# Reordering a state-space stage and moving the second bias of an expert mixture

**Trace summary.** One profiled execution on the slowest core, in us unless ns is written; L12 is line 12 of the kernel. 1 busy time (PEld: TensorE's weight loads), 2 busy tenths in 40 slices (PEclk: granted clock), 3 DMA queues, 4 the chain that ended last, 5 costly groups with the idle time before them and its releaser, 6 DMA issues.

```text
span 2223.2 us, 34366 instructions
## 1 busy us (share of the span) xinstructions
PE 1971.4 (89%) x11629; PEld 1549.7 (70%) x11629; DVE 1085.4 (49%) x2029; ACT 784.4 (35%) x2868; POOL 458.5 (21%) x502
## 2 busy tenths in 40 slices
PE   7999988987979968997999889999879966888997
PEld 6999975545655544665888878889769953555674
DVE  4444545764236755644555544444331135665443
ACT  2222225764136742223555422222223322653221
POOL 0111132132011101111343301111012210111772
PEclk9999998997989988998999999999879986888999
DMA  9000000000020001103000030000045544000333
GB/s 305 1 0 0 0 21 24 1 1 1 0 97 1 1 1 43 40 2 152 1 0 0 0 152 1 0 0 1 22 159 173 187 145 129 1 1 24 98 102 114
DMA packets 38327, 111.39 MB, mean 50 GB/s; under 512 B 7214, under 2 KB 20726, under 8 KB 32118
## 3 DMA queue, kind: packets, MB, share of 16 engines
q1 hardware_dynamic: 31494, 91.54, 12.0%
q0 software_dynamic: 6720, 18.36, 2.6%
HBM read 97.56 MB, written 12.32 MB: 49 GB/s over the span
## 4 chain that ended last, share of the span: by engine, by line
PE 79%; DVE 10%; issue 5%; ACT 4%; POOL 1%; DMA 1%; DVEq 0%; SPq 0%; POOLq 0%; ACTq 0%
PE bank L420 12%; PE bank L477 8%; PE bank L429 5%; PE bank L1430 5%; PE bank L466 4%; PE bank L1583 4%; PE bank L442 4%; PE bank L1594 4%; PE bank L692 3%; PE bank L1930 3%; PE bank L1334 2%; PE bank L1409 2%; PE bank L751 2%; ACT work L876 2%; PE bank L381 2%
## 5 line engine op out<-in xcount | busy, mean ns | idle before, releaser
L420 PE MATMUL bank<-work,arena_a 128*128 128x256 f32 x1024 | 234.6, 383 | 2.4 <-issue 1.8
L374 POOL TENSOR_TENSOR work<-work,small 128x512 f32<-128x512 f32 x98 | 101.9, 1040 | 642.2 <-DVE small L368 642.2
L420 PEld LDWEIGHTS bank<-work,arena_a 128*128 128x128 f32 x1024 | 196.4, 192 | 30.3 <-issue 2.2
L876 ACT ACTIVATE work<-bank,small 128x128 f32<-128x128 f32 x512 | 180.1, 382 | 71.1 <-DVE small L703 71.0
L605 ACT ACTIVATE work<-bank 128x512 f32<-128x512 f32 x96 | 57.3, 597 | 397.1 <-PE bank L466 397.1
L362 ACT ACTIVATE work<-bank,small 128x128 f32<-128x128 f32 x392 | 138.8, 366 | 166.3 <-DVE small L355 166.3
L692 PE MATMUL bank<-ident,work 128*128 128x128 f32 x768 | 111.7, 293 | 31.3 <-ACT work L876 11.5
L703 DVE TENSOR_REDUCE small<-bank 128x8 f32<-128x1024 f32 (+1 forms) x96 | 117.3, 1223 | 38.2 <-PE bank L751 22.7
L692 PEld LDWEIGHTS bank<-ident,work 128*128 128x128 f32 x768 | 91.9, 150 | 55.9 <-issue 22.8
L477 PE MATMUL bank<-arena_a,work 128*128 128x256 f32 x512 | 127.4, 393 | 1.4 <-ACT work L605 1.4
L466 PE MATMUL bank<-work 128*128 128x128 f32 x768 | 106.7, 283 | 17.0 <-issue 14.0
(11 more groups left out here) (353 smaller groups left out, 3862.2 us busy)
## 6 DMA issues: line engine op xcount, KB each, us to landing
arena_a<-in_fc SPq DMA_DIRECT2D x23, 1028.0 KB, 5.0
arena_b<-in_fc SPq DMA_DIRECT2D x8, 1024.0 KB, 13.1
arena_a<-pairs SPq DMA_DIRECT2D x24, 256.0 KB, 5.5
arena_a<-in_w13e SPq DMA_DIRECT2D x4, 1408.0 KB
arena_a<-in_codes SPq DMA_DIRECT2D x8, 384.0 KB, 3.2
arena_a<-in_scales SPq DMA_DIRECT2D x8, 384.0 KB, 3.7
arena_b<-in_w2e SPq DMA_DIRECT2D x2, 1408.0 KB
arena_a<-in_wq SPq DMA_DIRECT2D x4, 512.0 KB, 10.9
```

Source lines behind the costliest of these rows:

```text
L374: pool.tensor_tensor(probs, probs, rsum[:, r, 0:nh].unsqueeze(2).to_broadcast([P, nh, w]), ALU.mult).then_inc(probs_ready.sem, 1)
L420: last = pe.matmul(PJ[n][:, j * nt:(j + 1) * nt], w[:, k, h * P:(h + 1) * P], v[:, k, :], start=(k == 0), stop=(k == DC - 1))
L876: last = act.activation(PRP[u % 2][:, j * P:(j + 1) * P], SCP[u % 2][:, j * P:(j + 1) * P], ACT.Exp, bias=nmaxp[u % 2][:, j:j + 1], scale=1.0,
```

**Timings so far.**

- time, median of 3 runs: 2223.86 us (2223.84 to 2225.58)
- the profiled execution: 2225.05 us, span 2223.2 us
- TensorE matmul busy: 1971.4 us (89%)
- VectorE busy: 1085.4 us (49%)
- ScalarE busy: 784.4 us (35%)
- GpSimd busy: 458.5 us (21%)
- mean granted TensorE clock: 0.929

**Task.**

```python
# stage 8: each token goes to its 2 best of 8 experts
logits = xf @ gate_w + gate_b
top_val, top_idx = top_k(logits, 2)
comb = ...softmax(top_val) spread over the experts, times alpha     # [e, t]
for w1, b1, w2, b2, w in experts:
    h = gelu(xf @ w1 + b1)
    out = out + (h @ w2 + b2) * w[:, None]      # b2: the second bias
x = x + out

# stage 9
x_conv = causal_depthwise_conv(x, conv_w, conv_b)       # 4 taps
Bmat, Cmat = (x @ Wxproj.T)[..., :64], (x @ Wxproj.T)[..., 64:128]
delta   = softplus((x @ Wxproj.T)[..., 128:])           # the step width
deltaA  = exp(-exp(A_log) * delta)
Bu      = delta * Bmat * (x_conv @ Winproj.T)
h       = scan of h[t] = deltaA[t] * h[t-1] + Bu[t]
x = x + (Cmat * h) @ Woutproj.T + D * x_conv            # D * x_conv: the skip term
```

**Change tried.** In stage 8 the turning of the coefficients moves from the routing to behind the first tile's `upper` product, and the product for the second bias, with its four additions to x, moves behind the last tile of the loop.

In stage 9 the projection for the step width is made first, and VectorE's part of the softplus comes after one tap of the convolution, with the other two taps behind it. The skip term is turned by TensorE into four banks of its own, and the output projection goes into four others, two sequences to a bank. VectorE adds each of the eight banks to x, 512 columns at a time, and takes the statistics for the next norm right after the second addition of each pair of sequences.

```diff
-        takes_stats = (0, 1, 3, 6, 7, 8, 10)
+        takes_stats = (0, 1, 3, 6, 7, 8, 9, 10)
...
-        bias_banks, turn_banks, upper_banks, lower_banks = psum[3:7], (psum[0], psum[7]), psum[1:5], psum[5:7]
+        bias_banks, turn_banks, upper_banks, lower_banks = psum[1:5], (psum[0], psum[7]), psum[1:5], psum[5:7]
...
+
+        def pe_turn_coefs():
             pe.wait_ge(coefs_ready, 1)
             for b in range(B):
-                last = pe.transpose(psum[1 + b // 4][0:8, (b % 4) * P:(b % 4 + 1) * P], dense8[:, b, :], ident[:, :])
+                last = pe.transpose(psum[5 + b // 4][0:8, (b % 4) * P:(b % 4 + 1) * P], dense8[:, b, :], ident[:, :])
             last.then_inc(coefs_turned, 1)
 
...
-                if i == 1:
-                    pe.wait_ge(bias_added, 1)
...
             def lower(i, e):
                 if i >= 2:
                     pe.wait_ge(lower_copied, i - 1)
+                else:
+                    pe.wait_ge(coefs_copied, 1)
...
                 if i == 0:
+                    pe_turn_coefs()
                     pe.wait_ge(loaded["fc2"], 16 * 8)
                 else:
                     lower(i - 1, e)
                 e = pe.value_load(r8.expert_of[0:1, i:i + 1], min_val=0, max_val=7)
             lower(NT8 - 1, e)
+            pe_bias()
 
...
+        def dve_copy_coefs():
             dve.wait_ge(coefs_turned, 1)
             for h in range(2):
-                dve.tensor_copy(coefT8[:, h * 512:(h + 1) * 512], psum[1 + h][0:8, :]).then_inc(dve_own, V.up())
-            own()
+                dve.tensor_copy(coefT8[:, h * 512:(h + 1) * 512], psum[5 + h][0:8, :]).then_inc(dve_own, V.up())
+            dve.wait_ge(dve_own, V.now())
             dve.sem_inc(coefs_copied, 1)
 
...
+            for i in range(NT8):
+                if i + 1 < NT8:
+                    turned(i + 1)
+                if i:
+                    lowered(i - 1)
+                else:
+                    dve_copy_coefs()
+            lowered(NT8 - 1)
             dve.wait_ge(bias_ready, 1)
             for q in range(4):
                 pair_ = x[:, 2 * q:2 * q + 2, :]
                 dve.tensor_tensor(pair_, pair_, bias_banks[q][:, :].rearrange("p (t n) -> p t n", t=2), ALU.add
                                   ).then_inc(dve_own, V.up())
             dve.wait_ge(dve_own, V.now())
-            dve.sem_inc(bias_added, 1)
-            for i in range(NT8):
-                if i + 1 < NT8:
-                    turned(i + 1)
-                if i:
-                    lowered(i - 1)
-            lowered(NT8 - 1)
             for q in range(4):
...
+        skip_banks, scan_banks = (psum[4], psum[5], psum[0], psum[1]), (psum[6], psum[7], psum[2], psum[3])
...
         def dve_scan():
+            def own():
+                dve.wait_ge(dve_own, V.now())
+
             dve.wait_ge(loaded["w9"], 16 * 9)
             dve.wait_ge(xnt_done.sem, xnt_done.at(B))
             xk = [xnT[:, k, :].rearrange("p (b t) -> p b t", b=B) for k in range(DC)]
+
+            def tap(d):
+                for k in range(DC):
+                    dve.scalar_tensor_tensor(xc[k][:, :, d:P], xk[k][:, :, 0:P - d], cw[:, k, 3 - d:4 - d],
+                                             xc[k][:, :, d:P], ALU.mult, ALU.add).then_inc(dve_own, V.up())
+
             for k in range(DC):
                 dve.tensor_scalar(xc[k], xk[k], cw[:, k, 3:4], cbias[:, k:k + 1], ALU.mult,
                                   ALU.add).then_inc(dve_own, V.up())
-            for d in range(1, 4):
-                dve.wait_ge(dve_own, V.now())
-                for k in range(DC):
-                    dve.scalar_tensor_tensor(xc[k][:, :, d:P], xk[k][:, :, 0:P - d], cw[:, k, 3 - d:4 - d],
-                                             xc[k][:, :, d:P], ALU.mult, ALU.add).then_inc(dve_own, V.up())
-            dve.wait_ge(dve_own, V.now())
-            dve.sem_inc(aux3_ready.sem, 1)
-            for k in range(DC):
-                dve.tensor_scalar(dx[:, k, :], xc[k].rearrange("p b t -> p (b t)"), dskip[:, k:k + 1], None,
-                                  ALU.mult).then_inc(dve_own, V.up())
-
-            dve.wait_ge(aux_ready.sem, aux_ready.at(3))
+            own()
+            tap(1)
+            dve.wait_ge(aux_ready.sem, aux_ready.at(1))
             for i in range(2):
                 half = slice(i * 512, (i + 1) * 512)
                 dve.tensor_scalar(sp_[:, half], psum[4 + i][0:64, :], 0.0, None, ALU.max).then_inc(dve_own, V.up())
                 dve.tensor_scalar(sn_[:, half], psum[4 + i][0:64, :], 0.0, None, ALU.min).then_inc(dve_own, V.up())
-            dve.wait_ge(dve_own, V.now())
+            own()
             dve.tensor_tensor(sn_, sn_, sp_, ALU.subtract).then_inc(aux4_ready.sem, 1)
+            for d in (2, 3):
+                tap(d)
+                own()
+            dve.sem_inc(aux3_ready.sem, 1)
+            for k in range(DC):
+                last = dve.tensor_scalar(dx[:, k, :], xc[k].rearrange("p b t -> p (b t)"), dskip[:, k:k + 1], None, ALU.mult)
+            last.then_inc(skip_scaled, 1)
             dve.wait_ge(aux5_ready.sem, aux5_ready.at(1))
-            dve.tensor_tensor(dl_, dl_, sp_, ALU.add).then_inc(dve_own, V.up())
-            dve.wait_ge(dve_own, V.now())
-            dve.sem_inc(aux6_ready.sem, 1)
+            dve.tensor_tensor(dl_, dl_, sp_, ALU.add).then_inc(aux6_ready.sem, 1)
+            dve.wait_ge(aux6_ready.sem, aux6_ready.at(1))
+            dve.wait_ge(aux_ready.sem, aux_ready.at(2))
             for i in range(2):
                 half = slice(i * 512, (i + 1) * 512)
-                dve.tensor_tensor(bu_[:, half], dl_[:, half], psum[i][0:64, :], ALU.mult).then_inc(dve_own, V.up())
-            dve.wait_ge(dve_own, V.now())
+                last = dve.tensor_tensor(bu_[:, half], dl_[:, half], psum[i][0:64, :], ALU.mult)
+            last.then_inc(gates_used, 1)
+            dve.wait_ge(gates_used, 1)
             dve.wait_ge(aux2_ready.sem, aux2_ready.at(1))
             for i in range(2):
                 half = slice(i * 512, (i + 1) * 512)
                 dve.tensor_tensor(bu_[:, half], bu_[:, half], psum[6 + i][0:64, :], ALU.mult).then_inc(dve_own, V.up())
             dve.wait_ge(aux5_ready.sem, aux5_ready.at(2))
-
             dve.memset(da_.rearrange("p (b t) -> p b t", b=B)[:, :, 0:1], 0.0).then_inc(dve_own, V.up())
-            dve.wait_ge(dve_own, V.now())
+            own()
             dve.tensor_tensor_scan(hh_, da_, bu_, 0.0, ALU.mult, ALU.add).then_inc(dve_own, V.up())
-            dve.wait_ge(dve_own, V.now())
+            own()
+            dve.wait_ge(aux_ready.sem, aux_ready.at(3))
             for i in range(2):
                 half = slice(i * 512, (i + 1) * 512)
-                last = dve.tensor_tensor(hh_[:, half], hh_[:, half], psum[2 + i][0:64, :], ALU.mult)
-                last.then_inc(slice_ready.sem, 1)
-            for b in range(B):
-                dve.wait_ge(out_ready.sem, out_ready.at(b + 1))
-                dve.tensor_tensor(x[:, b, :], x[:, b, :], psum[b % 4][:, 0:DM], ALU.add).then_inc(out_done.sem, 1)
+                dve.tensor_tensor(hh_[:, half], hh_[:, half], psum[2 + i][0:64, :], ALU.mult).then_inc(slice_ready.sem, 1)
+
+            def add_pair(j, bank):
+                seqs = x[:, 2 * j:2 * j + 2, :]
+                return dve.tensor_tensor(seqs, seqs, bank[:, :].rearrange("p (t n) -> p t n", t=2), ALU.add)
+
+            for j in range(4):
+                if j % 2 == 0:
+                    dve.wait_ge(skip_turned, j // 2 + 1)
+                add_pair(j, skip_banks[j]).then_inc(dve_own, V.up())
+            own()
+            for j in range(4):
+                dve.wait_ge(out_ready.sem, out_ready.at(j + 1))
+                add_pair(j, scan_banks[j]).then_inc(out_done.sem, 1)
+                dve.wait_ge(out_done.sem, out_done.at(j + 1))
+                dve_stats(2 * j, 2)
+            own()
 
...
-            for n, w in enumerate((wB, wC, wD)):
+            for n, w in ((2, wD), (0, wB), (1, wC)):
...
-            pe.wait_ge(slice_ready.sem, slice_ready.at(2))
-            for b in range(B):
-                if b >= 4:
-                    pe.wait_ge(out_done.sem, out_done.at(b - 3))
-                toks = slice(b * P, (b + 1) * P)
-
-                pe.matmul(psum[b % 4][:, 0:DM], hh_[:, toks], wOut, start=True, stop=False, skip_group_check=True)
-                for k in range(DC):
-                    last = pe.matmul(psum[b % 4][:, k * P:(k + 1) * P], dx[:, k, toks], ident[:, :],
-                                     start=False, stop=(k == DC - 1), skip_group_check=True)
+
+            def skip(j):
+                for t in range(2):
+                    for k in range(DC):
+                        last = pe.transpose(skip_banks[j][:, t * DM + k * P:t * DM + (k + 1) * P],
+                                            dx[:, k, (2 * j + t) * P:(2 * j + t + 1) * P], ident[:, :])
+                return last
+
```

(19 more changed lines are left out.)

**After the run.** The edit saved 1.0% of the run time.

The changed kernel took 2201.99 us (median of 4 runs, 2200.06 to 2203.55) against 2223.85 us of the kernel before (4 runs, 2221.88 to 2225.58). The ratio is 0.9899, with a 95% interval of 0.9883 to 0.9914: 21.9 us or 1.0% faster. The profiled execution took 2200.06 us, with a span of 2198.3 us.

The account below looks back on a forecast made before the run. Two stretches that overlap with no other stage were taken to set the span: stage 9 saves 15 to 17 us, stage 8 2 us, summed as 17 to 18 us off, giving 2206 us, between 2201 and 2211.

Parts of the forecast that it names:

- The state-space stage should save 15 to 17 us: Stage 9, head and tail, where nothing overlaps with another stage: shortening both should save 15 to 17 us.
- The head should shrink by 3.3 us: Start of stage 9, VectorE's taps and softplus: two taps fill the 3.55 us wait for ScalarE, saving about 3.3 us.
- The tail takes 8 to 11 us, with VectorE or TensorE last: End of stage 9, 22.1 us before: VectorE needs some 8.3 us, TensorE's eight products about 9.8 us at half clock.
- The mixture should give 2 us, not 7: Stage 8: moving the 7.2 us bias product behind the loop saves 2 us, as the loop's start loses the rest.
- The slower way: Stage 8's expert loop: half clock for some 40 us without the bias warm-up, losing 20 us, 2227 us; slower 0.02.

**Why the prediction was right, and where it was off.**

The forecast was 17 to 18 us off, 2206 us, with 2201 to 2211 us as the range; measured were 21.9 us off, 2201.99 us. The main cause is the one named: in the tail of the state-space stage TensorE no longer carries the skip term. With the skip term put back there as products with the identity (its four additions on VectorE gone, the rest of the change kept), that stage took 50.2 us instead of 38.7 us, 11.5 of the 15.75 us that it had gained. The kernel then took 2223.8 us, as much as before; in the traces 5.3 us of that loss lie in the next stage, the channel attention, which ran at a lower clock, and not in the tail.

- *The state-space stage should save 15 to 17 us.* It saved 15.75 us (54.40 to 38.65 us). (The forecast's own terms, 3.3 us for the head and 11.1 to 14.1 us for the tail, add up to 14.4 to 17.4 us, and with 2 us for the mixture its 15 to 17 us make 17 to 19 us, not 17 to 18.) Of this the tail, from the start of the product of the scan with C to the next norm, gave 13.9 us (23.47 to 9.53 us) and the head 1.8 us (from 24.15 to 22.34 us behind the first projection).
- *The head should shrink by 3.3 us.* It shrank by 1.8 us. VectorE's wait for ScalarE did vanish, but the step width's projection was priced at full clock, 3.5 us, as the projections before had run; it took 6.1 us, the first 4.9 us of them at half clock, and VectorE waited 1.98 us for it. The half clock comes with the other half of the change: with the mixture alone changed the projections also started at half clock, and the state-space stage grew by 2.2 us; with the state-space stage alone changed they ran at full clock. Even there the head shrank by 2.45 us and not 3.3: VectorE waited 1.46 us for a later product, the input projection, which ran partly at half clock (mean 0.69).
- *The tail takes 8 to 11 us, with VectorE or TensorE last.* From the first product behind the scan to the last statistics it took 8.6 us (1842.97 to 1851.54). VectorE set the end, and had no idle time there: TensorE's eight products took 5.01 us, not 9.8, since the clock was still full at their start. Their clock did not set the length: with the state-space stage alone changed they took 6.88 us at a lower clock, and the tail, counted from the product of the scan with C, was 9.53 us in both kernels. With the skip term off the tail, pairing the additions and taking the statistics early adds little: undone, they cost 0.24 us in the stage, and the kernel took 2203.1 us.
- *The mixture should give 2 us, not 7.* This is the term that was mis-sized: it gave 5.50 us. The argument was that of the 7.2 us of bias product some 5 us would be lost again, because the start of the expert loop would wait for gathered rows, take over the turning of the coefficients, and inherit the half clock. All three happened, and cost less than was set aside for them. The first tile's products started 4.5 us earlier behind the stage's norm (36.3 us instead of 40.8 us), and the full clock came back 39.0 us behind that norm instead of 45.8 us, within the first tile instead of at its end. So the first tile took 5.02 instead of 6.22 us, and the turning of the coefficients, at full clock, held TensorE for 0.87 us. At the stage's end the 3.72 us of bias product and 2.48 us of additions vanished in the wait for the returning rows, as forecast.
- *Nothing was set down for the stage behind.* What shortens the two stretches was taken to shorten the span by as much, so the channel attention was taken as fixed. In these two executions it nearly was (130.29 and 131.23 us), but that is luck: the same code took 139.7 us behind the state-space stage changed alone and 136.5 us when the whole change was delayed by 1.2 us. With the parts measured singly, one would have read 7.8 us and nothing, and thought that most of the whole came from their interplay; 9.4 and 5.6 us of those differences are the channel attention at a lower clock. Each of these lengths is from one execution.
- *The slower way,* that without the early bias product TensorE would keep the half clock for some 40 us of the expert loop, did not come: the clock rose 4.9 us after the loop's first transposes.

Of the 21.9 us, 1.6 us stay unaccounted for by the stages from the mixture on. The stages ahead have the same code and took 4.6 us less in the profiled execution after than in the one before, but in other kernels with that same code they varied by up to 9.8 us; whether any of that belongs to the change is open.

**What to carry to other kernels.**

Work that adds into the same bank as a late product, but does not depend on it, need not wait for it: turned early into banks of its own it costs additions on another engine, here four on VectorE in 2.5 us, which stand in the very tail that VectorE now ends. Price a late burst on TensorE by the clock that it will have behind a wait, and not by its operations alone: the 48 matmul records of the old tail took 18.5 us at a granted clock of 0.50, the 16 of the new one 5.0 us at 0.73.

```profile
1855.50:1874.00 18.50, 18.47 (x48) 0.50 0.26 95
1842.97:1847.98 5.01, 5.00 (x16) 0.73 0.64 137
```

When parts of a change do not add up, set the stages side by side, untouched ones too, with the granted clock beside each, and move the start of the suspicious one by a microsecond or two of dead work before believing in an interplay.

**What the runs showed of the hardware.**

TensorE's granted clock made the same 784 matmuls of an untouched stage last from 130.3 us (mean granted clock 0.81) to 139.7 us (0.76), and 2.2 us of pure delay ahead of it took 9.2 us off (one execution of each kernel). In every trace the stage starts at 1.2 GHz after VectorE's norm; then the clock rises to 2.4 GHz, holds for between 10 and 55 us in the executions shown, and from there on falls and rises in turn. The Trainium skill, "TensorE: Matmul & The Clock Gate", Part 1, says that what watches TensorE's activity is free-running and does not start anew with a kernel, and its section on HAM oscillation tells of a clock that goes up and down where the matmuls pause again and again for DMA. The traces fit the first: a shift of 1.2 us alone moved the stage from 131.2 to 136.5 us. They show the second without its DMA, whose share in this stage is 0.02 at most over its length. The same Part 1 puts the cost of warming up below 1% of a typical kernel and advises against fitting a count of slow matmuls. Here the difference that the clock made in a single stage, 9.4 us of 2216 us, is below 1% too, but more than the 7.8 us that this kernel had gained in all.

The skip term's 16 transposes of 128x128 took 1.97 us at full clock, 0.12 us and one matmul record each; the products with the identity that they replace were two matmul records each, at 0.29 us a record at half clock.
